# Two chained cross-attention layers: raw rows regrouped before they are normalised, and the layer-1 output projection moved up

### What does this kernel compute?

```python
# layer 0 (8 heads of 40): text attention plus a small second branch over 4 extra tokens
query = hidden_states @ Wq
hs = _mha(query, enc @ Wk, enc @ Wv)                      # softmax(q k / sqrt(d)) v, 73 keys
ca_q1 = jnp.einsum('btc,th->bch', ca, Wq_ca)              # channels as queries
ca_hs1 = _mha(ca_q1[:, indices, :], residual, residual)   # keys and values are the rows of x
ca_hs2 = _mha(ca_hs1 @ Wq, ca @ Wk_ca, ca @ Wv_ca)        # 4 keys
x = (hs + ca_hs2) @ Wout + b_out + residual
# layer 1 (20 heads of 16, 77 keys)
probs = softmax(x @ Wq1 @ k1 / 4)
x = concat_heads(probs @ v1) @ Wo + bo + x
```

### What was edited?

In both layers the raw rows are stored as soon as they are out of PSUM, together with the gathering of the denominators, and are loaded regrouped. The reciprocals are spread straight into the regrouped layout (rb0, rb1), and VectorE multiplies there: 120 x 512 and 80 x 256 instead of 128 x 1024 for layer 0, 128 x 768 instead of 128 x 1280 for layer 1. Each layer has its own buffers (atu0, atu1, rb0, rb1). Layer 1's high part is now copied at the end of the slot that made the values, where its multiplication is, and no longer in the next slot; its low part follows on GpSimd there. Layer 0's high part is copied on ScalarE right behind the layer-1 exponentials. The second branch's rows are normalised in place in uc, behind the SM maxima instead of ahead of them. OUT moves from behind SM to behind the second query projection, and its additions on VectorE move with it. xkeys loses its padding (41 instead of 64 columns a head) and is loaded in the slot that uses it. On the queue the order follows.

```diff
 def job_order():
         if s1:
             jobs(b, "Q", 1)
+        if s4 and s1:
+            jobs(e, "OUT", 0, 1)
...
             jobs(b, "SM", 0, 1, 2)
-        if s4 and s1:
-            jobs(e, "OUT", 0, 1)
...
 # SyncE
+                if s2:
+                    sp.wait_ge(u0_st, 32 * (c + 1))
+                    if c:
+                        sp.wait_ge(at0lo_ready, c)
+                    rows = u0_d.rearrange("r (j q) -> (r j) q", q=SQ)
+                    for odd in range(2):
+                        sp.dma_start(atu0[0:120, odd, :], rows[192 * odd:192 * odd + 120]).then_inc(at0u_in, 16)
+                    sp.dma_start(atu0[0:80, 2, :], u0b_d.rearrange("(o r) q -> r o q", o=2)[0:D0]).then_inc(at0u_in, 16)
+                    drained(sp, "CU", c, 0, 1)
+                    sp.dma_start(denc[:, :], uc[D0:128:64, :, :]).then_inc(denc_in, 16)
+                    sp.wait_ge(rec0_st, 16 * (c + 1))
+                    if c:
+                        sp.wait_ge(at0_ready, c)
+                    for odd in range(2):
+                        sp.dma_start(rb0[0:120, odd, :], r0_d[odd].rearrange("(j q) -> j q", q=SQ)[0:3].unsqueeze(0).to_broadcast([D0, 3, SQ])).then_inc(rb0_in, 16)
+                    sp.dma_start(rb0[0:80, 2, :], r0_d[:, 3 * SQ:4 * SQ].unsqueeze(0).to_broadcast([D0, 2, SQ])).then_inc(rb0_in, 16)
                     sp.wait_ge(recc_ready, c + 1)
                     sp.dma_start(rc_d.rearrange("e n -> (e n)").rearrange("(p n) -> p n", p=128), recc[:, :]).then_inc(recc_st, 16)
...
+                if s1:
+                    drained(sp, "Q", b, 0, 1)
+                    for v, part in enumerate((q0hi, q0lo, q0hi)):
+                        sp.dma_start(q_d[:, :, v].rearrange("g r q -> r g q"), part.bitcast(f32)).then_inc(q_st, 16)
+                if s2:
                     sp.wait_ge(recc_st, 16 * (c + 1))
                     for odd in range(2):
                         sp.dma_start(rbc[64 * odd:64 * odd + 48, :, :].rearrange("p a c -> p (a c)"),
                                      rc_d[odd].unsqueeze(0).to_broadcast([48, PAIRS * CAD])).then_inc(rbc_in, 16)
-                    sp.wait_ge(u0_ready, c + 1)
-                    sp.dma_start(u0_d.rearrange("o r j q -> (o r) j q"), u0[:, :, :]).then_inc(u0_st, 16)
...
                 if s3 and d < LAST:
                     drained(sp, "PV1", d, 0, 1, 2)
                     sp.dma_start(den1[:, :], u1[D1:128:32, :, :]).then_inc(den1_in, 16)
+                    for s in range(4):
+                        sp.dma_start(u1_d[s].rearrange("j d q -> d j q"), u1[32 * s:32 * s + D1, :, :]).then_inc(u1_st, 16)
                     sp.wait_ge(rec1_ready, d + 1)
                     sp.dma_start(r1_d.rearrange("s n -> (s n)").rearrange("(p n) -> p n", p=128), rec1[:, :]).then_inc(rec1_st, 16)
...
+                    sp.wait_ge(u1_st, 64 * (d + 1))
+                    if d:
+                        sp.wait_ge(at1lo_ready, d)
+                    rows = u1_d.rearrange("s j d q -> (s j d) q")
+                    sp.dma_start(atu1[:, 0:2, :], rows[0:256].rearrange("(a p) q -> p a q", p=128)).then_inc(at1u_in, 16)
+                    for odd in range(2):
+                        sp.dma_start(atu1[64 * odd:64 * odd + 64, 2, :], rows[256:320]).then_inc(at1u_in, 16)
                     sp.wait_ge(rec1_st, 16 * (d + 1))
-                    for s in range(4):
-                        sp.dma_start(rb[32 * s:32 * s + D1, :, :].rearrange("p a q -> p (a q)"),
-                                     r1_d[s].unsqueeze(0).to_broadcast([D1, 5 * SQ])).then_inc(rb1_in, 16)
...
+                    heads = r1_d.rearrange("s (j q) -> (s j) q", q=SQ)
+                    for k in range(2):
+                        sp.dma_start(rb1[:, k, :], heads[8 * k:8 * k + 8].unsqueeze(1).to_broadcast([8, D1, SQ])).then_inc(rb1_in, 16)
+                    for odd in range(2):
+                        sp.dma_start(rb1[64 * odd:64 * odd + 64, 2, :], heads[16:20].unsqueeze(1).to_broadcast([4, D1, SQ])).then_inc(rb1_in, 16)
...
                 if s1:
                     drained(sp, "PV0", b, 0, 1)
                     sp.dma_start(den0[:, :], u0[D0:128:64, :, :]).then_inc(den0_in, 16)
+                    sp.dma_start(u0_d, u0[:, 0:3, :].rearrange("p j q -> p (j q)")).then_inc(u0_st, 16)
+                    sp.dma_start(u0b_d, u0[:, 3, :]).then_inc(u0_st, 16)
                     sp.wait_ge(rec0_ready, b + 1)
...
-                    sp.wait_ge(u1_ready, d + 1)
-                    for s in range(4):
-                        sp.dma_start(u1_d[s].rearrange("j d q -> d j q"), u1[32 * s:32 * s + D1, :, :]).then_inc(u1_st, 16)
...
-                    drained(sp, "CU", b, 0, 1)
-                    sp.dma_start(denc[:, :], uc[D0:128:64, :, :]).then_inc(denc_in, 16)
...
 # ScalarE
                 if s3:
                     layer1_exp(d)
+                if s2:
+                    act.wait_ge(at0_ready, c + 1)
+                    copy(at0hi[0:120, 0:2, :], atu0[0:120, 0:2, :])
+                    copy(at0hi[0:80, 2, :], atu0[0:80, 2, :]).then_inc(at0hi_ready, 1)
...
 # VectorE
                     nc.vector.reciprocal(recc[:, :], denc[:, :]).then_inc(recc_ready, 1)
-                    dve.wait_ge(rb0_in, 32 * (c + 1))
-                    tt(flat(u0), flat(u0), flat(rb)[:, 0:4 * SQ], ALU.mult).then_inc(u0_ready, 1)
-                if s4:
-                    dve.wait_ge(at1u_in, 48 * (f + 1))
-                    cp(flat(at1hi), flat(atu)).then_inc(at1hi_ready, 1)
+                    dve.wait_ge(at0u_in, 48 * (c + 1))
+                    dve.wait_ge(rb0_in, 48 * (c + 1))
+                    tt(atu0[0:120, 0:2, :], atu0[0:120, 0:2, :], rb0[0:120, 0:2, :], ALU.mult)
+                    tt(atu0[0:80, 2, :], atu0[0:80, 2, :], rb0[0:80, 2, :], ALU.mult).then_inc(at0_ready, 1)
...
+                if s4 and s1:
+                    layer1_out(f)
                 if s1:
                     ca_maxima(*range(6))
-                if s2:
-                    dve.wait_ge(rbc_in, 32 * (c + 1))
-                    tt(flat(hsc), flat(uc), flat(rbc), ALU.mult).then_inc(hsc_ready, 1)
...
                         reduce_max_neg(dst, src).then_inc(free_of("SM", j, b), 1)
-                if s4 and s1:
-                    layer1_out(f)
+                if s2:
+                    dve.wait_ge(rbc_in, 32 * (c + 1))
+                    tt(flat(uc), flat(uc), flat(rbc), ALU.mult).then_inc(hsc_ready, 1)
...
                 if s3 and d < LAST:
+                    dve.wait_ge(at1u_in, 48 * (d + 1))
                     dve.wait_ge(rb1_in, 64 * (d + 1))
-                    tt(flat(u1), flat(u1), flat(rb), ALU.mult).then_inc(u1_ready, 1)
+                    tt(flat(atu1), flat(atu1), flat(rb1), ALU.mult).then_inc(at1_step, 1)
+                    dve.wait_ge(at1_step, d + 1)
+                    cp(flat(at1hi), flat(atu1)).then_inc(at1hi_ready, 1)
```

More of the change, by code:

```diff
@@ L21 @@
 WQ0C, WOC, WQ1C = H + CA_ROW - G0[2] + HT, 384, 384
-KB = 220
+KB, XK = 220, HEADS0 * (D0 + 1) + 24
 HEADS_OF_TILE = [[0, 2, 4], [1, 3, 5], [6, 7]]
@@ L188, in xattn_kernel @@
         x1 = [x1all[:, 3 * k:3 * k + 3, :] for k in range(3)]
-        xkeys = sb("xkeys", [128, QT, HEADS0, 64])
+        xkeys = sb("xkeys", [128, QT, XK])
         cast = sb("cast", [97, CCOL], f32r)
@@ L207, in xattn_kernel @@
         denc, recc = sb("denc", [128, 12]), sb("recc", [128, 12])
-        hsc = sb("hsc", [128, PAIRS, CAD])
-        atu = sb("atu", [128, 3, SQ])
+        atu0, atu1 = sb("atu0", [128, 3, SQ]), sb("atu1", [128, 3, SQ])
         at0hi, at0lo = sb("at0hi", [128, 3, SQ], f32r), sb("at0lo", [128, 3, SQ], f32r)
@@ L228, in xattn_kernel @@
         sel_whole = flat(uc)[:, 0:6 * KEYS1]
-        k2bd, v2bd = u0, atu
+        k2bd, v2bd = u0, atu0
         v2whi = flat(at1hi).rearrange("p (a n) -> p a n", a=2)
         v2wlo = flat(at0lo).rearrange("p (a n) -> p a n", a=2)
-        spare = xkeys[:, :, :, :].rearrange("p k h d -> p (k h d)")
+        spare = flat(xkeys)
         vz, onez = spare[0:KEYS1, 0:HEADS1 * 32], spare[0:KEYS1, HEADS1 * 32:HEADS1 * 32 + 64]
@@ L267, in xattn_kernel @@
         rb0_in, rb1_in, rbc_in = (sem(n) for n in ("rb0_spread", "rb1_spread", "rbc_spread"))
-        u0_ready, u1_ready, u0_st, u1_st = (sem(n) for n in ("u0_normalised", "u1_normalised", "u0_stored", "u1_stored"))
+        at0_ready, u0_st, u1_st = (sem(n) for n in ("at0_normalised", "u0_stored", "u1_stored"))
         at0hi_ready, at0lo_ready, at1hi_ready, at1lo_ready = (sem(n) for n in ("at0hi_ready", "at0lo_ready", "at1hi_ready", "at1lo_ready"))
+        at1_step = sem("at1_normalised")
         v2w_in, hsc_ready = sem("v2w_loaded"), sem("hsc_ready")
@@ L338, in _, with store_out @@
                 s1, s2, s3, s4 = b < B, 0 <= c < B, 0 <= d < B, 0 <= e < B
+                def store_out(n):
+                    drained(sp, *(("OUT", n, 0, 1) if n < LAST else ("OUL", n, 0, 1, 2)))
+                    sp.dma_start(t["out"][n], x1[n % 3]).then_inc(out_st, 16)
```

(118 more changed lines are left out.)

20 lines of the change are left out of this document (6 added, 14 removed).

### What does the profiler show before the change?

How to read it: one execution, slowest core, us unless ns; L and a number is a source line. 1 busy time by engine, 2 the same in 40 slices (tenths; PEclk the granted TensorE clock), 3 DMA queues, 4 the chain that set the end, 5 groups by cost and what they waited for, 6 DMA issues and landing times.

```text
span 379.5 us, 7914 instructions
## 1 busy us (share of the span) xinstructions
PE 333.3 (88%) x3044; PEld 255.1 (67%) x3044; DVE 197.5 (52%) x424; ACT 161.1 (42%) x343; POOL 116.5 (31%) x124
## 2 busy tenths in 40 slices
PE   3998878999989999799969997989799989689596
PEld 2767565678657877687758675867686767349355
DVE  5552109352853686347733873477337743525554
ACT  3542363326632662366246615561366136440160
POOL 5746050234004520551055105410550131232111
PEclk9996999999956999899999999999899899868899
DMA  8999927704384567566766775677566754511402
GB/s 247 259 326 319 212 91 214 197 7 112 108 248 97 122 163 227 149 125 165 234 152 123 182 235 133 134 173 243 130 139 166 236 138 91 159 64 41 119 2 83
DMA packets 52324, 60.44 MB, mean 159 GB/s; under 512 B 17712, under 2 KB 44112, under 8 KB 52288
## 3 DMA queue, kind: packets, MB, share of 16 engines
q1 hardware_dynamic: 52288, 59.94, 59.2%
HBM read 37.50 MB, written 22.05 MB: 157 GB/s over the span
## 4 chain that ended last, share of the span: by engine, by line
DMA 39%; PE 30%; SPq 12%; ACT 8%; DVE 7%; issue 4%; DVEq 0%; ACTq 0%
DMA u_scratch<-u 10%; DMA den<-u 8%; DMA atu<-u_scratch 4%; DMA recc_scratch<-recc 4%; DMA denc<-uc 3%; PE bank L481 3%; DMA q_scratch<-q 3%; SPq L364 3%; PE bank L638 2%; ACT u L771 2%; PE bank L464 2%; ACT prob L854 2%; SPq L421 2%; ACT prob L861 2%; SPq L410 2%
## 5 line engine op out<-in xcount | busy, mean ns | idle before, releaser
L781 ACT ACTIVATE prob<-bank 77x512 f32<-77x512 f32 (+1 forms) x96 | 41.4, 528 | 20.4 <-PE bank L526 20.2
L892 DVE TENSOR_REDUCE negm<-bank 128x5 f32<-128x385 f32 (+2 forms) x88 | 42.5, 552 | 12.0 <-PE bank L761 12.0
L1154 POOL TENSOR_TENSOR at0lo<-atu,at0hi 120x512 fp32r<-120x512 f32 x8 | 10.1, 1267 | 93.3 <-ACT at0hi L771 93.3
L854 ACT ACTIVATE prob<-bank 73x512 f32<-73x512 f32 x32 | 16.4, 592 | 44.6 <-PE bank L709 44.6
L524 PE MATMUL bank<-q,kp 32*77 32x256 f32 x320 | 27.6, 427 | 6.1 <-ACT prob L781 2.0
L892 DVE TENSOR_REDUCE negmc<-bank 128x2 f32<-128x512 f32 x48 | 29.4, 681 | 2.9 <-PE bank L536 2.9
L1129 POOL TENSOR_TENSOR at1lo<-atu,at1hi 128x512 fp32r<-128x512 f32 x7 | 8.9, 1271 | 71.1 <-DVE at1hi L958 71.1
L771 ACT ACTIVATE q<-bank 120x512 fp32r<-120x512 f32 (+3 forms) x32 | 15.7, 490 | 29.1 <-PE bank L455 28.8
L678 PE MATMUL bank<-at0hi,wo 120*128 120x256 f32 x48 | 16.9, 352 | 10.9 <-issue 10.9
L1085 POOL TENSOR_TENSOR cast<-ca,small 96x1536 fp32r<-96x1536 f32 x8 | 22.0, 2752 | 13.5 <-PE bank L715 13.0
L861 ACT ACTIVATE prob<-bank 128x512 f32<-128x512 f32 x48 | 25.3, 619 | 0.0
(11 more groups left out here) (174 smaller groups left out, 865.5 us busy)
## 6 DMA issues: line engine op xcount, KB each, us to landing
q_scratch<-q SPq DMA_DIRECT2D x24, 360.0 KB, 5.3
q0s<-q_scratch SPq DMA_DIRECT2D x8, 960.0 KB
xkeys<-in_xkeys SPq DMA_DIRECT2D x8, 512.0 KB, 3.7
u_scratch<-u SPq DMA_DIRECT2D x8, 512.0 KB, 3.6
xt<-in_xt SPq DMA_DIRECT2D x8, 384.0 KB, 3.6
rb<-rec_scratch SPq DMA_DIRECT2D x16, 192.0 KB, 3.8
out_t<-x SPq DMA_DIRECT2D x8, 384.0 KB, 2.4
rbc<-recc_scratch SPq DMA_DIRECT2D x16, 144.0 KB, 2.7
```

The source lines that it names most:

```text
L781: nc.scalar.activation(p1[:, h:h + n, :].rearrange("p h q -> p (h q)"), ps_of("SC1", j, d)[0:KEYS1, 0:n * SQ], ACT.Exp, scale=SCALE1)\
L854: nc.scalar.activation(p0[:, 2 * j:2 * j + 2, :].rearrange("p h q -> p (h q)"), ps_of("SC0", j, b)[0:KEYS0, :], ACT.Exp, scale=SCALE0)\
L892: return nc.vector.tensor_reduce(out=out, in_=in_, axis=AX, op=ALU.max, negate=True)
```

### What were the times without the change?

| | |
|---|---|
| median of 2 runs | 386.85 us (381.59 and 392.1) |
| profiled execution | 381.32 us; span of the instructions 379.5 us |
| TensorE matmul busy | 333.3 us, 88% |
| TensorE weight load busy | 255.1 us, 67% (overlaps the matmuls) |
| VectorE busy | 197.5 us, 52% |
| ScalarE busy | 161.1 us, 42% |
| GpSimd busy | 116.5 us, 31% |
| DMA | 60.44 MB, 159 GB/s |
| granted TensorE clock, mean | 0.936 |
| chain that ended last | DMA 39%, TensorE 30%, SyncE's queue 12%, ScalarE 8%, VectorE 7%, issue 4% |

### Faster or slower?

The edit cost 9.9% of the run time.

The changed kernel took 421.96 us (median of 11 runs, 417.75 to 427.49); the kernel before took 389.59 us in runs beside it (median of 10, 380.74 to 395.12). The ratio is 1.099, 95% interval 1.091 to 1.106: slower by a tenth, where 376.5 us was forecast.

The account below looks back on a forecast made before the run. The prediction took TensorE as the fullest engine in slots of about 38.9 us. Steady slots gain 3 us together and the drain 2 to 3; 5 us against the profiled 381.3 gave 376.5 us, range 365 to 388.

Parts of the forecast that it names:

- The wait at O goes: TensorE's wait ahead of layer 0's output projection, 10.9 us over five slots, was expected to go nearly whole.
- S2 waits 2 us a slot: Ahead of S2, about 2 us in five or six slots, for VectorE's three maxima and uc's multiplication.
- The drain: In the drain, uc's denominators, gathered only at 325.52 behind layer-1 stores, leave earlier: worth 2 to 3 us.
- The other side: Layer 1's reciprocals land 2 us later, holding M1; with S2's wait six slots grow 2 us each: 394 us.

### Why was the prediction wrong?

The main cause: the layer-1 output projection (OUT) was the work that TensorE did while VectorE finished the maxima of the second branch's channel scores (CS) and of layer 0's scores (SM) and the multiplication of uc, for which S2, the second branch's last scores, waits. Moved up, it cost twice. Its 24 matmuls (2.8 us) now stand ahead of CS, whose maxima VectorE takes first, so that S2 came 15.0 us behind M1, the products from which a slot is counted, and not 12.2. And in its old place TensorE now stopped, 21.2 us in seven slots, and ran at a granted clock of 0.50 behind the stop, so that the next slot started 28.9 us behind S2 and not 25.9. With OUT alone put back the kernel took 393.7 us instead of 422.0, beside 388.9 us for the kernel before: 28 of the 32 us.

The runs take the two costs apart. Means over the five steady slots (the second to the sixth of seven from M1 to M1) in us, first matmul to first matmul, and the time:

| kernel | M1 to CS | M1 to S2 | S2 to next M1 | time |
|---|---|---|---|---|
| before | 4.1 | 12.2 | 25.9 | 389.6 |
| changed | 7.6 | 15.0 | 28.9 | 422.0 |
| changed, OUT put back | 4.1 | 12.2 | 26.5 | 393.7 |
| changed, layer 0's spread reciprocals (rb0) loaded earlier | 7.1 | 14.0 | 28.7 | 409.1 |
| changed, uc multiplied ahead of the SM maxima | 7.6 | 12.7 | 28.3 | 405.9 |
| changed, 24 matmuls of constants in the wait at S2 | 7.3 | 15.0 | 27.3 | 415.3 |
| the same, and ScalarE's split of the next x moved behind its first copy of uc | 7.1 | 15.6 | 26.1 | 410.0 |

Putting OUT back moved its additions on VectorE too (1.19 us), and no run separates them from the matmuls. By the trace the matmuls weigh more: CS came 3.5 us later on average, and of these TensorE waited 0.9 us for those additions (4.5 us in five slots).

**The wait at O goes: right, but it was no gain.** The prediction booked the 10.9 us that TensorE waited ahead of layer 0's output projection as time won. The wait did go. With OUT put back, S2 to that projection (O) then took 6.3 us instead of 7.7, but O to the next M1 took 20.1 instead of 18.1. The wait hid slack in a loop that TensorE does not close by itself: S2's softmax, layer 0's maxima, layer 1's rows and denominators on the queue, layer 0's denominators behind them, VectorE's maxima, M1. From S2 to M1 that loop took 25.9 us in the kernel before and 26.5 with OUT back, wherever in it TensorE waited.

**S2 waits 2 us a slot: named, and mis-sized.** This is the first step that failed. The prediction counted what VectorE still has to do behind the SM products, three maxima (1.50 us) and one multiplication (0.96), and put at nothing what OUT's matmuls delay in their new place. The wait was 3.0 us on average. CS began 7.6 us behind M1 instead of 4.1, and VectorE, which stood idle 11.9 us for it (2.9 before), had all its maxima still to do. In two of the five slots CS came 8.3 to 8.4 us behind M1: there TensorE also waited 1.6 and 1.7 us for OUT's additions, which stand behind layer 0's multiplication and so behind rb0; with rb0 loaded earlier the kernel took 409.1 us. And the multiplication of uc itself took up to twice as long, see below. With uc multiplied ahead of the three maxima S2's wait fell to 1.6 us a slot and the time to 405.9 us.

**The clock: missing from the sum.** This is the second step. The prediction set a wait of 2 us at S2 against one of 2.2 us at O, as if waits cost only their length. The changed kernel's TensorE around S2, in order of time (start us, us, instruction):

```profile
194.72 0.90 PE L614 MATMUL bank<-kbd,q 120*128 120x220 f32 x6
199.07 2.77 PE L629 MATMUL bank<-wk,uc 128*96 128x32 f32 x16 [3.44 <-DVE uc L990]
201.76 1.94 PE L639 MATMUL bank<-prob,v 77*32 77x256 f32 x16
...
204.36 2.79 PE L639 MATMUL bank<-prob,v 77*32 77x256 f32 x24
```

The same sixteen products of S2 took 1.55 us, and the 24 products of probabilities and values (L639) 1.50, with OUT put back and the clock at 1.00; here they took 2.77 and 2.79 at 0.50. A shorter stop cost as much: with uc multiplied ahead of the three maxima, TensorE stopped 1.01 us there, and the way from S2 to layer 0's output projection (O) took 9.70 us at 0.50 all the same. The length of the stop alone does not give the price; the 2.50 us that the kernel before waited at O in the slot shown were followed by a stage at 1.00. The chain shows where the clock returned, in the middle of the output projection, where the distance of two matmuls goes from 0.21 to 0.12 us:

```profile
209.99 0.21 PE bank L680
...
210.73 0.12 PE bank L681
```

The Trainium skill, page "TensorE: Matmul & The Clock Gate", section "What's actually happening", says that the array's clock passes at half rate unless TensorE has lately been busy; the 0.50 behind the 3.44 us stop agrees.

**How much of the loss is the clock.** Less than its rows suggest. With 24 matmuls of constants put into the wait, S2 to O ran at full clock, 5.1 us instead of 9.8, and the kernel still took 415.3 us, because O to M1 grew from 19.0 to up to 24.2 us. With ScalarE's split of x moved out of the way as well, it took 410.0 us, with full clock in all stages of the slot shown. There M1 to S2 stayed as long as in the changed kernel, 15.6 us, and S2 to M1 was back at 26.1, near the 25.9 of before. So of the 5.8 us by which a slot grew on average, 2.8 are the longer way from M1 to S2, and the other 3.0 the low clock, as far as the loop through the queue lets it count.

**The drain: no gain.** The prediction gave 2 to 3 us for the earlier gathering of uc's denominators. It did come at once, at 358.62, right behind the copy of uc that ended at 358.54 (in the kernel before 1.3 us behind it). But the loads of rb0 now stand between it and the store of its reciprocals, and S2 came 10.1 us after it instead of 7.9 (9.2 with rb0 loaded earlier). From the last S2 to the end the trace of before shows 46.1 us and that of the changed kernel 54.4, at granted clocks of 0.85 and 0.69. Most of this difference cannot be put down to the change: with uc multiplied ahead of the three maxima, where the drain has the same order, it was 47.5 us at 0.82.

**The other side as it was named.** The prediction's worst case, 394 us, had layer 1's reciprocals land 2 us later and hold back the maxima. They did land later: counted from S2, layer 1's multiplication began after 18.3 us in the slot of before, 22.0 in the changed kernel, and 19.7 with the constants and the moved split, where VectorE waited 9.17 us for them at full clock. But what VectorE waited for last ahead of the maxima was another thing on the same queue, layer 0's denominators, 0.48 us behind that work there and 0.75 us in the changed kernel. The worst case had the wait at S2 in it at its own length, without the low clock and the delayed CS, and so stayed 28 us short.

What stays open: with OUT put back 1 to 4% remain over the kernel before. The traces show layer 1's reciprocals, layer 0's denominators, rb0 and S2's wait for uc in it; which of them it is was not isolated.

### What carries over to other kernels?

Work that looks movable on the fullest engine may be the cover for another engine's latency: before moving it, list what that engine still has to finish for the next product, and ask what is left in between. Ask as well what the moved work now stands ahead of: if that is the first link of the other engine's chain, the whole chain starts later. A wait that is removed is a gain only if the loop that closes the slot runs through it; cut the slot into stages and check that the following stage does not grow by the same amount. And price a new stop of TensorE with the slower matmuls behind it, even one of 1 us.

### What did the runs show of the hardware?

VectorE's multiplication of uc by rbc, 128 x 768 with both inputs in SBUF, took 0.96 to 1.97 us for the same shape in the changed kernel. In the steady slot above it started while GpSimd ran a subtraction (from 196.94, 1.26 us):

```profile
196.94 1.26 POOL L1155 TENSOR_TENSOR at0lo<-atu,at0hi 120x512 fp32r<-120x512 f32 x1 [13.84 <-ACT at0hi L772]
198.16 1.44 POOL L1156 TENSOR_TENSOR at0lo<-atu,at0hi 80x256 fp32r<-80x256 f32 x1
```

```profile
197.05 1.97 DVE L990 TENSOR_TENSOR uc<-uc,rbc 128x768 f32<-128x768 f32 x1
```

In the kernel before GpSimd was idle at that point and the multiplication, with another target, took 0.96 us; GpSimd's second subtraction, 0.72 us there, took 1.44 here. The lengths roughly fit one waiting for the other in turn: 1.97 is the first subtraction's remaining 1.15 us and some 0.8 more, and the second then waits for VectorE. The Trainium skill, page "SBUF — State Buffer", section "Who interferes with whom", says that a VectorE instruction with two SBUF inputs and a GpSimd instruction that reads SBUF block each other, whichever starts second; these rows agree. Nothing here was run to isolate it, and it is at most 1 us of the 3.0 us wait.
